# Convolution and state-space block: the load of shifted rows moved behind a store on the same DMA queue

## The chip, the cores and the metric

One core of one Trainium2 chip. The metric is the device time of one execution in microseconds (us); of several runs the median is given. The engines are TensorE (PE), VectorE (DVE), ScalarE (ACT), GpSimd (POOL) and SyncE (SP). Here SP does no arithmetic: it waits for semaphores and issues the kernel's DMAs, all in one program order.

## The reference

Input x has the shape (4, 64, 256, 256), f32. Two layers follow each other, each a residual over a group norm of 32 groups.

```python
def _L0_conv_ref(x, w_in, w_dw, fft_weight, w_out):
    h = jnp.einsum('oi,bihw->bohw', w_in, x)              # 64 -> 3*170 channels
    gate, x_sp, x_fr = jnp.split(h, 3, axis=1)
    sp = depthwise 3x3 convolution of x_sp with w_dw, 'SAME'
    fr = per 8x8 patch: irfft2(rfft2(x_fr) * fft_weight)
    fused = jax.nn.gelu(gate, approximate=False) * (sp + fr)
    return jnp.einsum('oi,bihw->bohw', w_out, fused)
...
x = x + _L0_conv_ref(_gn(x), ...)
# layer 1: two S5 state-space blocks over the pixels, one along the rows
# and one along the columns, each with layer norms and a small matrix product,
# joined by a 128 -> 64 product
x = x + _L1_conv_ref(_gn(x), ...)
```

## The kernel before

For each of the four batch images the kernel runs layer 0 (`l0_*`), then the column direction and the row direction of layer 1 (`pa_*`, `pb_*`). Each engine has a program of its own, and semaphores join them. The change is in layer 0 alone, in SP's program `l0_sp`.

Layer 0 works on 64 tiles per image (`NT`); tile t is half of strip st = t // 2, which is 8 image rows by 256 columns. A pair of tiles thus makes one strip, and SP's loop runs over 32 strips. The steps that matter here:

- `load_raw` brings a strip of x with its border rows into `raw`, twice (two partition halves, one shifted by a column), 640 KB each. `load_xt` brings the same pixels patch by patch into `XT`.
- ACT's `p1(t)` (L1135) adds the mean and rounds into `P[t % 2][0]`; DVE's `p2(t)` (L1143) makes the remainder in `P[t % 2][1]`. Together they are the tile `PP[t % 2]`, in two-part precision.
- `load_h_rows(t)` copies rows of `PP[t % 2]` from the lower 64 partitions to all of `HH[t % 2]`, from on-chip memory to on-chip memory: two DMAs of 585 KB, 4680 B per row. It waits for `p2` of tile t and for the last use of the buffer, `gate42` of tile t-2. The semaphore is `h0` or `h1`.
- PE uses `HH` for the convolution (`conv`, L868), for `pointwise` (L882) and for `gate42` (L889). The first use of tile t+1's `HH` is `pointwise(t + 1, 0)`, in the loop's turn for tile t, where `h_there` waits for both DMAs. PE's order in a turn is fixed: `gate`, `conv(t, 0)`, `forward(t + 2)`, `conv(t, 1)`, `finv(t)`, `point(t + 1, 0)`, `gate42(t)`, `pointwise(t + 1, 0)`, `pointwise(t + 1, 1)`, `wout(t - 1)`, `pointwise(t + 1, 2)`, `conv(t + 1, 0)`, `point(t + 1, 1)`, `finv42(t)`.
- DVE's `x1(t - 1)` (L1208) adds the product of `wout` to x, into `x1h` (half of the tile `xo`). When both tiles of a strip are there, SP stores `x1h` by rows to `x1h_d`: two DMAs of 256 KB.
- ACT's `columns(st)` (L1029) rearranges a strip of `x1h` by columns into `x1v`, and tells it with the semaphore `x1v`. ACT runs it in turn t = 2st+3, ahead of `ge42(t)`, `uc(t + 1, 0)`, `uc(t + 1, 1)` and `p1(t + 2)`. SP then stores `x1v` to `x1v_d`: four DMAs of 128 KB, in contiguous pieces of 4 rows x 8 columns. Layer 1 reads both tensors back.
- `gn1_sp` brings parts of the next image (`ginb`, L651) for its group norm, at every second strip.

SP's turn for strip st is, in this order: `gn1_sp` at even st; wait for `x1` of the strip; H load of tile 2st+4; XT loads of tiles 2st+6 and 2st+7; raw load of strip st+3; x1h stores of st; H load of tile 2st+5; wait for `x1v`; x1v stores of st. For t of 64 or more `load_h_rows` and `load_xt` do nothing, and the raw load ends with strip 31. All the DMAs above go to the same queue.

Of the kernel before, what the change touches and what calls it, by code (L numbers as in the profile page):

```python
# [110 lines left out]
def build(nc, a, NB):  # L111
# [534 lines left out]
    def gn1_sp(e, b, k):  # L646
        if k >= 2:
            e.wait_ge(sem["gn1b"], 16 * b + k - 1)
        for h in range(2):
            src = a["x"][b, :, 128 * h + 8 * k:128 * h + 8 * k + 8, :].rearrange("c h w -> c (h w)")  # L650
            e.dma_start(gin[b > 0][k % 2][64 * h:64 * h + 64, :], src).then_inc(sem[f"gin{k % 2}"], 16)  # L651
# [48 lines left out]
    def sth_there(e, b, st):  # L700
        e.wait_ge(sem[f"sth{st % 2}"], 32 * (16 * b + st // 2 + 1))

    def stv_there(e, b, st):
        e.wait_ge(sem[f"stv{st % 2}"], 64 * (16 * b + st // 2 + 1))
# [4 lines left out]
    def load_h_rows(e, b, t):  # L709
        if t >= NT:  # L710
            return
        e.wait_ge(sem["p2"], NT * b + t + 1)
        if t >= 2:
            e.wait_ge(sem["gate42"], NT * b + t - 1)
        for p in range(2):
            e.dma_start(HH[t % 2][64 * p:64 * p + 64, :, :].bitcast(F32),
                        PP[t % 2][0:64, :, 130 * p:130 * p + 1170].bitcast(F32)).then_inc(sem[f"h{t % 2}"], 16)

    def load_raw(e, b, st):
        lo, hi = (1 if st == 0 else 0), (9 if st == 31 else 10)  # L720
        for h in range(2):
            e.dma_start(raw[st % 3][64 * h:64 * h + 64, lo:hi, 1 - h:257 - h],
                        a["x"][b, :, 8 * st - 1 + lo:8 * st - 1 + hi, :]).then_inc(sem[f"raw{st % 3}"], 16)

    def load_xt(e, b, t):
        if t >= NT:
            return
        if t >= 3:
            e.wait_ge(sem["fa"], NT * b + t - 2)
        elif b:  # L730
            e.wait_ge(sem["fa"], NT * b)
        e.dma_start(XT[t % 3][:], a["xT"][b, t]).then_inc(sem[f"xt{t % 3}"], 16)
# [4 lines left out]
    def ahead_0(e, b):  # L737
        if b:
            e.wait_ge(sem["X"], 16 * phase(b - 1, 0) + NG)
            e.dma_start(LW[:], lw_d).then_inc(sem["lw"], 16)  # L740
        load_raw(e, b, 0)
        load_xt(e, b, 0)
        e.dma_start(Rfwd[:], a["k_Rfwd"]).then_inc(sem["rt"], 16)
        e.dma_start(Rblk[:], a["k_Rblk"]).then_inc(sem["rt"], 16)
        e.dma_start(R42[:], a["k_R42"]).then_inc(sem["rt"], 16)

    def l0_sp(e, b):
        if not b:
            ahead_0(e, b)
            load_h_rows(e, b, 0)  # L750
            load_xt(e, b, 1)
            load_raw(e, b, 1)
            load_h_rows(e, b, 1)
            load_xt(e, b, 2)
            load_raw(e, b, 2)
            load_h_rows(e, b, 2)
        for t in (3, 4, 5):
            load_xt(e, b, t)
        if b:
            store_rows(e, b - 1, NG - 2)  # L760
        if b + 1 < NB:
            if b:
                e.wait_ge(sem["finh"], M * b)
            gn1_sp(e, b + 1, 0)
        load_h_rows(e, b, 3)
        for st in range(32):
            if b and st == 1:
                store_rows(e, b - 1, NG - 1)
            if b + 1 < NB and st % 2 == 0 and st < 30:
                gn1_sp(e, b + 1, st // 2 + 1)  # L770
            e.wait_ge(sem["x1"], NT * b + 2 * st + 2)
            load_h_rows(e, b, 2 * st + 4)
            load_xt(e, b, 2 * st + 6)
            load_xt(e, b, 2 * st + 7)
            if st + 3 < 32:
                e.wait_ge(sem["p2"], NT * b + 2 * st + 2)
                e.wait_ge(sem["p1"], NT * b + 2 * st + 2)
                load_raw(e, b, st + 3)
            for p in range(2):
                e.dma_start(x1h_d[b, p, :, 8 * st:8 * st + 8, :], x1h[st % 2][:, p, :, :]).then_inc(sem[f"sth{st % 2}"], 16)  # L780
            load_h_rows(e, b, 2 * st + 5)
            if st == 31:
                e.wait_ge(sem["x1va"], b + 1)
                e.wait_ge(sem["x1vp"], b + 1)
            else:
                e.wait_ge(sem["x1v"], 31 * b + st + 1)
            for p in range(2):
                for v in range(2):
                    e.dma_start(x1v_d[b, :, p, :, v, 4 * st:4 * st + 4, :].rearrange("k c h w -> c k h w"),
                                x1v[st % 2][:, :, p, v, :, :]).then_inc(sem[f"stv{st % 2}"], 16)  # L790
        for st in (30, 31):
            sth_there(e, b, st)
            stv_there(e, b, st)
        e.wait_ge(sem["fi42"], NT * (b + 1))
        ahead_a(e, b, 1)
# [489 lines left out]
    def ahead_a(e, b, d):  # L1285
        f = phase(b, d)
        if not d:
            e.wait_ge(sem["yd"], M * f)
        load_x(e, b, d, 0)
        load_x(e, b, d, 1)  # L1290
        if not d:
            e.wait_ge(sem["y"], M * f)
        for p in range(2):
            e.dma_start(Bwr[:, p, :].bitcast(F32), kc_d[d, p, :, 0:1024]).then_inc(sem["kB"], 16)
        if not d:
            e.wait_ge(sem["X"], NG * f)
        e.dma_start(TBi[:].rearrange("p a b -> p (a b)"), tb_d[d, :, 0:1024]).then_inc(sem["kTi"], 16)
# [332 lines left out]
    def store_rows(e, b, n):  # L1630
        g = order[n]
        e.wait_ge(sem["il"], M * b + 4 * (n + 1))
        for p in range(2):
            e.dma_start(a["out"][b, :, 16 * g:16 * g + 16, :].rearrange("c (h p) w -> p c h w", p=2)[p],
                        oh[64 * p:64 * p + 64]).then_inc(sem["ost"], 16)
# [332 lines left out]
    def sp(e):  # L1968
        setup_sp(e)
        meeting(e, 1, False)  # L1970
        for b in range(NB):
            l0_sp(e, b)
            for d in (1, 0):
                pa_sp(e, b, d)
                pb_sp(e, b, d)
# [130 lines left out]
```

## Time and profile before

| | |
|---|---|
| median of 3 runs | 9465.56 us (9462.79 to 9468.01) |
| profiled execution | 9465.56 us, its span 9463.8 us |
| PE busy | 8729.7 us, 92% of the span |
| DVE busy | 8174.7 us, 86% |
| ACT busy | 5391.1 us, 57% |
| one layer-0 stage (four in all) | about 1.05 ms, such as 2600 to 3650 us |
| one pair of tiles within it | 32.8 us |

The profile shows one execution. Busy time is given by engine; matmuls are pipelined and their ends modelled. A row of the timeline has its start, its length, the engine, the line of the kernel, the operation, and output <- input; "SPq" is SP's queue, whose rows show how long the issue of a DMA held it. "To landing" is the time from a DMA's issue to its completion. The DMA share is the mean busy share of the core's 16 DMA engines.

### The profile page before, as it was taken

What the parts mean: (1) busy time and instruction counts of PE and PEld (TensorE: products, weight loads), DVE (VectorE), ACT (ScalarE), POOL (GpSimd) and SP (SyncE); (2) the same over time, 40 slices, a digit from 0 to 9 for tenths busy, and PEclk for the clock granted to TensorE, in tenths of its full rate; (3) what the DMA queues carried; (4) which work ended last, traced back from release to release, by engine and by line L of the source; (5) the groups of instructions that cost most, each with busy time, mean ns of one, the idle gap of its engine ahead of it and who ended that gap; (6) DMA issues with size and microseconds to landing.
All of it is one profiled execution on the core that took longest, in us unless ns stands there. A gap on an engine that the chain in (4) does not pass through costs nothing.

```text
span 9463.8 us, 203022 instructions
## 1 busy us (share of the span) xinstructions
PE 8729.7 (92%) x81958; PEld 5940.0 (63%) x81958; DVE 8174.7 (86%) x11463; ACT 5391.1 (57%) x8539; POOL 1616.1 (17%) x1824
## 2 busy tenths in 40 slices
PE   1899989999899998998989999899998999889998
PEld 1577755656577775665657777465565777656565
DVE  7799989888799998888869999887886999898886
ACT  0455556566655555556765555645675555565666
POOL 0000003333300001232420000223341000023333
PEclk9899999999999999999999999999999999999999
DMA  4788876585688887558568888756666777675755
GB/s 109 169 177 181 179 171 219 178 253 154 166 178 177 183 178 208 181 170 252 163 165 181 179 182 168 237 159 207 201 179 148 165 165 164 151 227 178 250 161 154
DMA packets 1370032, 1719.03 MB, mean 182 GB/s; under 512 B 849788, under 2 KB 1081356, under 8 KB 1283852
## 3 DMA queue, kind: packets, MB, share of 16 engines
q1 hardware_dynamic: 1369100, 1706.04, 71.1%
q8 instruction: 653, 10.70, 0.5%
q14 instruction: 279, 2.29, 0.1%
HBM read 852.77 MB, written 514.86 MB: 145 GB/s over the span
## 4 chain that ended last, share of the span: by engine, by line
PE 79%; DVE 11%; issue 4%; ACT 2%; DMA 2%; SPq 1%; POOL 1%; DVEq 0%; ACTq 0%; POOLq 0%
PE ps L868 16%; PE ps L1781 15%; PE ps L1794 7%; PE ps L1805 5%; PE ps L882 4%; PE ps L832 3%; PE ps L1429 3%; PE ps L901 3%; PE ps L916 3%; PE ps L931 3%; PE ps L862 2%; PE ps L842 2%; PE ps L934 2%; PE ps L889 2%; DVE S L1563 2%
## 5 line engine op out<-in xcount | busy, mean ns | idle before, releaser
L1174 DVE SCALAR_TENSOR_TENSOR F<-U,LW,F 106x512 f32<-106x512 f32 x2048 | 1538.0, 751 | 63.6
L1781 PE MATMUL ps<-fp,Dwr 128*128 128x512 f32 x6144 | 1549.2, 401 | 1.7 <-DVE tt L1549 1.7
L1781 PEld LDWEIGHTS ps<-fp,Dwr 128*128 128x128 f32 x6144 | 1115.4, 188 | 618.0 <-ACT x L1870 291.3
L868 PE MATMUL ps<-P,WP 128*128 128x512 f32 x3072 | 922.7, 423 | 55.5 <-DMA H<-P 54.4
L1870 ACT ACTIVATE x<-ps,cst 128x512 f32<-128x512 f32 x512 | 351.8, 687 | 1038.3 <-PE ps L1794 1034.2
L1794 PE MATMUL ps<-XP,Cwr 128*128 128x512 f32 x3072 | 805.2, 399 | 82.4 <-DVE XP L1916 82.4
L1042 ACT ACTIVATE xr<-P 64x1024 fp32r<-64x1024 f32 x512 | 544.3, 1063 | 476.8 <-DVE P L1143 463.1
L868 PE MATMUL ps<-H,WP 128*128 128x512 f32 x3072 | 811.5, 399 | 0.0
L1927 DVE SCALAR_TENSOR_TENSOR x<-fx,g,x 128x512 f32<-128x512 f32 x512 | 383.0, 748 | 470.0 <-ACT x L1870 469.6
L1429 PE MATMUL ps<-fp,Bwr 128*128 128x512 f32 x3072 | 776.1, 403 | 1.2 <-DVE tt L1549 0.6
L1746 POOL TENSOR_TENSOR ah<-tW,ah 128x256 f32<-128x256 f32 x512 | 590.0, 1178 | 993.4 <-DVE tW L1934 992.1
L1003 ACT ACTIVATE G<-ps 106x512 f32<-106x512 f32 x256 | 153.3, 599 | 1038.6 <-PE ps L889 1038.6
L1092 POOL TENSOR_SCALAR xo<-xo 64x512 f32<-64x512 f32 x4 | 6.0, 1500 | 4310.8 <-DVE xo L1208 4310.8
L1794 PEld LDWEIGHTS ps<-XP,Cwr 128*128 128x128 f32 x3072 | 584.8, 191 | 229.8 <-issue 97.2
L1429 PEld LDWEIGHTS ps<-fp,Bwr 128*128 128x128 f32 x3072 | 582.0, 193 | 220.2 <-issue 99.0
L868 PEld LDWEIGHTS ps<-H,WP 128*128 128x128 f32 x3072 | 578.1, 188 | 148.0 <-issue 1.9
L1736 POOL TENSOR_TENSOR av<-tW,av 128x512 f32<-128x512 f32 x256 | 481.8, 1887 | 1093.1 <-DVE tW L1934 1093.1
L868 PEld LDWEIGHTS ps<-P,WP 128*128 128x128 f32 x3072 | 546.2, 192 | 177.7 <-DMA H<-P 56.7
L1805 PE MATMUL ps<-x,ctq 64*64 64x512 f32 x2048 | 551.6, 615 | 10.2 <-DVE x L1927 9.7
L1808 PE MATMUL ps<-x,Wq 64*64 64x512 f32 x2048 | 551.3, 615 | 0.0
L1019 ACT ACTIVATE U<-ps 106x390 f32<-106x390 f32 x768 | 381.0, 496 | 249.6 <-PE ps L882 238.6
L1152 DVE TENSOR_TENSOR Z<-ps,LW 128x680 f32<-128x680 f32 x512 | 440.9, 861 | 89.3 <-PE ps L832 81.6
(302 smaller groups left out, 17719.2 us busy)
## 6 DMA issues: line engine op xcount, KB each, us to landing
H<-P SPq DMA_DIRECT2D x512, 585.0 KB, 7.3
raw<-x SPq DMA_DIRECT2D x240, 640.0 KB, 9.4
fx_d<-fx SPq DMA_DIRECT2D x112, 1024.0 KB, 6.6
fl_d<-fp SPq DMA_DIRECT2D x112, 1024.0 KB, 7.0
fp<-fl_d SPq DMA_DIRECT2D x112, 1024.0 KB, 6.3
fx<-fx_d SPq DMA_DIRECT2D x112, 1024.0 KB, 5.4
XT<-xT SPq DMA_DIRECT2D x256, 256.0 KB, 7.4
x1h_d<-xo SPq DMA_DIRECT2D x256, 256.0 KB, 9.2
```

The costliest lines, as they stand in the source:

```text
L868: e.matmul(ps[2 + i][:], w(pw_, W_CONV + 128 * j, 128), m, start=(j == 0 and pw_ == 0 and px == 0), stop=False)
L1042: ins = e.activation(xr[t % 2][hf], src, ACT.Copy)
L1152: e.tensor_tensor(Z[t % 2][:, 4 * h:4 * h + 4, :].rearrange("q (j p) h -> q j (p h)", j=2), ps67[:, :, 0:2 * HID], Wt.unsqueeze(1).to_broa ...
L1174: ins = e.scalar_tensor_tensor(o, u, wd[0:106, i:i + 1], o, ALU.mult, ALU.add)
L1429: ins = e.matmul(o[:], Bwr[:, w, 128 * (2 * s + j):128 * (2 * s + j) + 128], fp[g % 2][x][:, s, :], start=(s == 0 and w == 0 and x == 0), ...
L1736: e.tensor_tensor(o, t, o, ALU.add).then_inc(sem["finv"], 1)
L1746: ins = e.tensor_tensor(o, t, o, ALU.add)
L1781: ins = e.matmul(bank(m)[:], Dwr[:, w, c:c + 128], fq[n % 2][x][:, s2, :], start=(s2 == 0 and w == 0 and x == 0), stop=False)
L1794: ins = e.matmul(bank(m)[:], Cwr[:, w, c:c + 128], XP[x][:, j, :], start=False, stop=(j == 1 and w == 1))
L1805: ins = e.matmul(ps[2][hf, :], ctq[hf, hf], X2[m % 2][hf, :], start=True, stop=True)
L1808: ins = e.matmul(ps[6 + m % 2][other, :], Wq[hf, hf], X2[m % 2][hf, :], start=True, stop=True)
L1927: e.scalar_tensor_tensor(X2[m % 2][:], fi[n % 2][:, s, :], g1[:, d:d + 1], X2[m % 2][:], ALU.mult, ALU.add).then_inc(sem["x2"], 1)
```

## The change

The call that loads the H rows of tile 2st+5 is moved from ahead of the wait for `x1v` to behind the x1v stores. Nothing else is touched.

```diff
@@ -778,7 +778,6 @@
                 load_raw(e, b, st + 3)
             for p in range(2):
                 e.dma_start(x1h_d[b, p, :, 8 * st:8 * st + 8, :], x1h[st % 2][:, p, :, :]).then_inc(sem[f"sth{st % 2}"], 16)
-            load_h_rows(e, b, 2 * st + 5)
             if st == 31:
                 e.wait_ge(sem["x1va"], b + 1)
                 e.wait_ge(sem["x1vp"], b + 1)
@@ -788,6 +787,7 @@
                 for v in range(2):
                     e.dma_start(x1v_d[b, :, p, :, v, 4 * st:4 * st + 4, :].rearrange("k c h w -> c k h w"),
                                 x1v[st % 2][:, :, p, v, :, :]).then_inc(sem[f"stv{st % 2}"], 16)
+            load_h_rows(e, b, 2 * st + 5)
         for st in (30, 31):
             sth_there(e, b, st)
             stv_there(e, b, st)
```

## Rows read from the trace of the kernel before

**Rows 1.** The page: busy time by engine, and the DMA queue in use.
```profile
PE 8729.7 (92%) x81958; PEld 5940.0 (63%) x81958; DVE 8174.7 (86%) x11463; ACT 5391.1 (57%) x8539; POOL 1616.1 (17%) x1824
...
q1 hardware_dynamic: 1369100, 1706.04, 71.1%
```
**Rows 2.** Windows, most of one layer-0 stage and one pair: busy, clock, DMA share, GB/s.
```profile
2662.00:3614.00 952.00, 951.23 (x12243) 692.20 (x12242) 913.54 (x1281) 524.55 (x815) 0.00 (x0) 1.00 0.84 177
...
2973.50:3006.30 32.80, 32.80 (x424) 23.89 (x423) 31.49 (x45) 18.02 (x29) 0.00 (x0) 1.00 0.78 163
```
**Rows 3.** Waits from 2680 to 3570 us: total us, times, longest us.
```profile
ACT G L1003 <- PE ps L889: 225.4, 54, 5.3
...
DVE xo L1208 <- PE ps L934: 16.9, 52, 0.3
```
**Rows 4.** Timeline of SP's queue over the pair of st = 11.
```profile
3013.48 2.08 SPq L780 DMA_DIRECT2D x1h_d<-xo  x2
3021.93 1.30 SPq L716 DMA_DIRECT2D H<-P  x2
3023.58 8.24 SPq L789 DMA_DIRECT2D x1v_d<-xo  x4
3031.86 1.46 SPq L651 DMA_DIRECT2D ginb<-x  x2
3038.37 3.15 SPq L716 DMA_DIRECT2D H<-P  x2
```
**Rows 5.** Timeline of ACT and DVE in the same pair.
```profile
3010.83 2.20 ACT L1029 ACTIVATE xo<-xo 64x512 f32<-64x512 f32 x4
...
3020.35 1.56 DVE L1143 SCALAR_TENSOR_TENSOR P<-raw,ga,P 128x1300 fp32r<-128x1300 f32 x1
```
**Rows 6.** Timeline of PE: first use of an odd tile's H, two pairs.
```profile
3032.27 1.24 PE L882 MATMUL ps<-H,WP 128*106 128x390 f32 x6
...
3327.11 1.06 PE L882 MATMUL ps<-H,WP 128*106 128x390 f32 x5
```
**Rows 7.** The H loads of these two pairs: issue, and us to landing.
```profile
L716 SPq DMA_DIRECT2D H<-P x2: 631/632/632, 3021.9 to 3022.6; - x2
...
DMA to landing us min/median/max: 5.3/6.4/7.5
...
L716 SPq DMA_DIRECT2D H<-P x2: 632/632/632, 3316.8 to 3317.4; - x2
...
DMA to landing us min/median/max: 5.0/6.5/7.9
```
**Rows 8.** Windows over the pair of st = 11; the last two columns are DMA's.
```profile
3014.50:3022.00 7.50, 7.50 (x94) 5.04 (x83) 7.10 (x11) 3.30 (x6) 0.00 (x0) 1.00 0.97 219
3022.00:3023.20 1.20, 1.20 (x7) 0.99 (x6) 1.20 (x2) 1.19 (x2) 0.00 (x0) 1.00 0.49 186
3023.20:3029.60 6.40, 6.40 (x57) 4.80 (x55) 6.19 (x11) 3.40 (x6) 0.00 (x0) 1.00 0.98 196
3029.60:3033.80 4.20, 4.20 (x93) 3.07 (x93) 4.17 (x7) 1.28 (x3) 0.00 (x0) 1.00 1.02 149
```
**Rows 9.** DMA packets by size, 3023.2 to 3029.4 and 3029.6 to 3034.
```profile
DMA packets 286, 1.24 MB, mean 199 GB/s; under 512 B 22, under 2 KB 22, under 8 KB 285
...
DMA packets 4010, 0.65 MB, mean 148 GB/s; under 512 B 3993, under 2 KB 3993, under 8 KB 3993
```
**Rows 10.** DMA from 3634.5 to 3640 us, x1v stores alone: packets, MB, share of 16 engines.
```profile
q1 hardware_dynamic: 4157, 0.52, 63.7%
```
**Rows 11.** Timeline of SP's queue at the end of a layer-0 stage.
```profile
3598.45 5.19 SPq L780 DMA_DIRECT2D x1h_d<-xo  x2
3613.03 1.31 SPq L716 DMA_DIRECT2D H<-P  x2
...
3633.97 2.99 SPq L789 DMA_DIRECT2D x1v_d<-xo  x4
```
**Rows 12.** Waits over the whole span: PE for H loads.
```profile
PE ps L868 <- DMA H<-P: 54.4, 4, 18.4
```

## The prediction

> **What bounds the kernel now.** I read the page's shares first [rows 1]: TensorE (PE) is busy 92% of the span and VectorE (DVE) 86%, which only says that the stages differ. The change lies in layer 0, so I took one layer-0 stage by itself [rows 2]. From 2662 to 3614 us PE is busy 951.23 of 952.00 us, at full granted clock; a single pair of tiles takes 32.8 us and PE is busy in all of it. "Busy" for PE is modelled, so I checked it with the waits of that stretch [rows 3]: ScalarE (ACT) waits for PE (225.4 us), DVE waits for PE (16.9 us), and no row has PE waiting for an engine or a DMA (its weight load has short waits, under matmuls that still run). So in this stage PE sets the pace: it can't be made faster by moving a DMA, and a wait put in front of one of its matmuls is added in full. DVE, busy 913.54 of 952 us, has little spare either, and it already waits for PE's `wout` ahead of `x1`.
>
> The third view is SyncE's (SP) queue over one pair, and what the 16 DMA engines do under it [rows 4, 8, 9]. All of this traffic goes over one queue, q1 [rows 1]. The DMA engines are 0.97, 0.98 and 1.02 busy in three of four successive slices of the pair: there is a standing backlog, and what is issued later is served later. The packet sizes show that it is served in order: from 3023.2 to 3029.4 there are 22 packets under 512 B among 286 (rows of H, 4680 B), although x1v stores were being issued from 3023.58 on; from 3029.6 on 3993 small ones go. The x1v store is the one transfer here that is cut into 128 B pieces (4 rows x 8 columns of f32).
>
> **The change, part by part.** It removes and adds nothing; it moves the H load of tile 2st+5 past a wait for `x1v` and past four x1v stores on SP.
>
> *The wait.* In the pair shown (st = 11) the `x1v` copies end at 3010.83 + 2.20 = 3013.03 [rows 5], before the x1h stores are issued (end 3013.48 + 2.08 = 3015.56) [rows 4]. The H load needs p2 of its tile, which ends at 3020.35 + 1.56 = 3021.91, and ACT's order puts `columns(st)` ahead of the `p1` which that p2 needs. The wait is thus over before the H load could go: 0 us, and it can't become longer than p2's.
>
> *SP's time to issue.* Now: H at 3021.93, then the four stores, 8.24 us. After: stores from 3015.56; if they again take 8.24 us, they end at 3023.80, and the first H load goes 1.9 us later than now. Behind it on SP stand the ginb loads of the next pair (now 3031.86) and the wait for `x1` (next H at 3038.37), both far away: 0 us.
>
> *The DMA engines' time.* This is the price. Four stores alone, at the end of the batch, take 63.7% of sixteen engines over 5.5 us [rows 10]: 0.637 x 5.5 = 3.50 us of all engines. Now they run after H's packets (3029.6 to 3033.8); after the change they run between x1h and H. Part of them goes into the gap between these two, 3022 to 3023.2 at a share of 0.49 [rows 8]: 0.51 x 1.2 = 0.61 us. Low bound of H's delay: 3.50 - 0.61 = 2.9 us. High bound: 4.2 us, the wall time in which the stores are now served, with their stragglers and no gap used. I take 3.2 (3.50, with half of the gap used, since the gap is partly the time from H's issue at 3021.93 to its first packets and partly stragglers of x1h). The 1.9 us of later issue lies inside this delay, not on top.
>
> A figure of the Trainium skill (DMA: Bandwidth & Descriptors, Specifications) speaks against so high a price: a fabric ceiling of 435 GB/s, by which 4 x 128 KB would take 1.2 us, less than the slack below, and the sum would be no change. The same table warns that transfers under 512 B miss line rate; the row shows about 0.52 MB in 3.50 us, some 150 GB/s, so the row decides.
>
> *What of it H can bear.* H's second half is issued at 3022.6 and lands 7.5 us later, 3030.1 [rows 7]. PE's first use is `pointwise`, L882 at 3032.27 [rows 6]: slack 2.2 us. In another pair, whose load lands later: 3327.11 - (3317.4 + 7.9) = 1.8 us. I take the middle, 2.0.
>
> *The stall.* 3.2 - 2.0 = 1.2 us per pair, in front of L882. Bounds: 2.9 - 2.2 = 0.7 and 4.2 - 1.8 = 2.4. What follows on PE is in fixed order (`pointwise`, `wout`, `finv42`), and DVE's `x1` waits for `wout`; so `x1`, the next p2 and the next H load all move by the stall. The next pair starts in the same relation, and the stall comes again instead of being absorbed once.
>
> *How often.* `load_h_rows(2st+5)` does something for st = 0 to 29. At st = 29 there is no raw load, and H is issued at 3613.03 with the x1h stores out since 3603.64 [rows 11]; the stores then drain before H, no stall. 29 x 4 batches = 116 pairs. At the last two steps the H load is none and the order is as now.
>
> *The other side of the move.* H of even tiles and the ginb loads no longer stand right behind the x1v stores (the even H issue takes 3.15 us at 3038.37 [rows 4]). PE doesn't wait for these: over the whole kernel PE waits for H four times, 54.4 us [rows 12], none of it in the stretch of [rows 3]. Gain 0.
>
> **Sum.** 116 x 1.2 = 139 us. The profiled execution took 9465.56 us (span 9463.8), which is also the median, so 9465.6 + 139 = 9605 us. By the bounds: 116 x 0.7 = 81, 9547 us; 116 x 2.4 = 278, 9744 us.
>
> **Rivals.**
> *A. Hidden anyway, no change (9466 us).* The stores may slip into idle DMA time, or H may run beside them. It decides if H's delay stays under its slack, 1.8 to 2.2 us. For it: the bytes are few (0.5 MB beside 1.2 MB of H), and the stores are issued 8 us earlier. Against it: the slice ahead of H has 0.97 share and only 0.61 us of gap [rows 8]. The page's 435 GB/s would lead here; the trace so far shows a third of that. The Trainium skill (DMA: Bandwidth & Descriptors, "Queues, rings and completion order") also says that a later transfer may finish its write before an earlier one on an engine; H could then land before stragglers of the stores. The packet rows show it starting behind them, so that would save little.
> *B. A heavier stall.* SP's issue is itself slowed by a backlog: the even H issue took 3.15 us, the four stores took 8.24 us behind H, but 2.99 us with nothing ahead [rows 4, 11]. If the raw loads' backlog holds the stores 1 us longer than 8.24 us, SP is free at 3024.8; if H's first issue is then blocked like that even one (3.15 us less the 0.65 us of a free one), the second starts at 3027.3 and lands 7.5 us later, 3034.8. Stall 3034.8 - 3032.27 = 2.5 us, 290 us in all: 9756 us. It decides if the second H issue starts after some 3026. For it: the stores do follow raw and x1h at once. Against: with no H ahead of them the stores may take the 2.99 us, not 8.24.
> *C. Faster.* If the even H loads or the ginb loads, freed of the stores ahead of them, let PE start sooner. The most that H waits could give is 54.4 us: 9411 us. It decides only if those four waits are for H loads issued behind x1v stores. Against it: the four with weight are the first matmuls of a batch (up to 18.4 us each), before the loop that is changed; and PE is at 951.23 of 952.
>
> **Chances and range.** My forecast (stall of 0.7 to 2.0 us per pair) 0.70; B 0.13; A 0.13; C 0.04. A difference under 0.2% (19 us) can't be told from none here. Slower: forecast and B, 0.83; same: A, 0.13; faster: C, 0.04. The likeliest case's own range is 9547 to 9698. The range of 8 in 10 starts at 9500 (a stall of 0.3 us per pair, between A and the low bound) and reaches to 9765, just past the high bound and B's 9756; left out are A, C and B's far end (0.03), 0.20.
>
> **What the profile after would show.** On SP: x1h, the four x1v stores back to back, then H, then ginb. H's odd load issued near 3024 in this pair's time and landing 3 us later than now. A new row: PE L882 waits for DMA H<-P, some 116 times, 1.2 us each, 140 us in all, in all four layer-0 stages alike; the pair at 34.0 us instead of 32.8. DMA share unchanged in sum, the 128 B packets ahead of H's. The other stages keep their length.
>
> **What would make it wrong.** A slack that is larger than two loads show; stores that drain faster when they stand behind large packets; a stall that PE wins back because its modelled busy time hides idle time; or a second H half held up on SP (B), which would double the price.

## The result, and the profile after

| | before | changed |
|---|---|---|
| median | 9464.17 us (9460.82 to 9468.01) | 9680.22 us (9671.85 to 9687.74) |
| profiled span | 9463.8 us | 9674.9 us |

The changed kernel takes 1.023 times as long (95% interval 1.0218 to 1.0243), 216 us more. The forecast was slower by 139 us.

The page of the changed kernel: the busy times and the queue (before: [rows 1]), the chain of work that ended last, and the group in which a new wait has come up. The last fence is the chain before:

```profile
PE 8792.1 (91%) x81958; PEld 5941.5 (61%) x81958; DVE 8178.5 (85%) x11463; ACT 5402.5 (56%) x8539; POOL 1604.1 (17%) x1824
...
q1 hardware_dynamic: 1369100, 1706.04, 68.9%
...
PE 51%; SPq 19%; DMA 11%; DVE 11%; issue 4%; ACT 2%; POOL 0%; DVEq 0%; ACTq 0%; POOLq 0%
...
L882 PE MATMUL ps<-H,WP 128*106 128x390 f32 x2304 | 514.6, 350 | 158.3 <-DMA H<-P 155.6
```
```profile
PE 79%; DVE 11%; issue 4%; ACT 2%; DMA 2%; SPq 1%; POOL 1%; DVEq 0%; ACTq 0%; POOLq 0%
```

The packets of the queue are the same to the last one; only their order differs. A wait of PE for H loads has come up, at L882, the line that the prediction named. The chain shows how such a wait looks: SP's queue (1% before, now 19%) and DMA (2%, now 11%) stand in it beside PE.

The waits of the changed kernel over the whole span (total us, times, longest us; before: [rows 3, 12]):

```profile
PEld ps L882 <- DMA H<-P: 209.5, 117, 3.2
...
PE ps L882 <- DMA H<-P: 155.6, 114, 2.8
...
DVE xo L1208 <- PE ps L934: 290.8, 236, 4.9
...
PEld ps L868 <- DMA H<-P: 52.7, 4, 15.8
```
Before, over the whole span:
```profile
DVE xo L1208 <- PE ps L934: 77.5, 236, 1.1
```

117 waits, one for each of the 116 pairs that were counted and one more; the four long ones at the batch starts are as before. DVE's wait for PE ahead of `x1` has grown from 77.5 to 290.8 us: the stall is handed on. All of the added time lies in the four layer-0 loops, but not in equal parts: from p2 of tile 5 to p2 of tile 63 they took 54, 63, 54 and 43 us longer.

One pair of the changed kernel: the timeline of SP's queue, then its two H issues with their landing, then the timeline of ACT, DVE and PE around them (before: [rows 4 to 7]):

```profile
3054.23 1.47 SPq L722 DMA_DIRECT2D raw<-x  x2
3055.75 2.12 SPq L780 DMA_DIRECT2D x1h_d<-xo  x2
3057.91 9.62 SPq L788 DMA_DIRECT2D x1v_d<-xo  x4
3067.63 1.43 SPq L716 DMA_DIRECT2D H<-P  x2
```
```profile
L716 SPq DMA_DIRECT2D H<-P x2: 619/694/770, 3067.6 to 3068.3; - x2
...
DMA to landing us min/median/max: 5.6/6.7/7.7
```
```profile
3053.19 2.19 ACT L1029 ACTIVATE xo<-xo 64x512 f32<-64x512 f32 x4
...
3062.72 1.56 DVE L1143 SCALAR_TENSOR_TENSOR P<-raw,ga,P 128x1300 fp32r<-128x1300 f32 x1
...
3073.83 0.96 PE L889 MATMUL ps<-H,WP 128*106 128x512 f32 x3
3076.08 1.32 PE L882 MATMUL ps<-H,WP 128*106 128x390 f32 x6 [1.28 <-DMA H<-P]
```

Read it against p2's end, 3064.28. The copies to columns were over at 3055.38, so SP goes on to the stores without waiting. They hold it for 9.62 us, until 3067.53, 3.3 us beyond p2. The second H load is issued at 3068.3 and lands 7.7 us later, at 3076.0, which is 11.7 us behind p2; before it was 8.2 us. PE starts at 3076.08.

The DMA engines in the same pair (windows; the last three columns are granted clock, DMA share, GB/s; before: [rows 8]):

```profile
3064.20:3066.00 1.80, 1.80 (x15) 1.44 (x10) 1.73 (x4) 1.63 (x2) 0.00 (x0) 1.00 1.14 234
3066.00:3067.00 1.00, 1.00 (x6) 0.76 (x6) 1.00 (x2) 0.98 (x2) 0.00 (x0) 1.00 0.19 30
3067.00:3069.50 2.50, 2.50 (x41) 1.82 (x40) 2.43 (x6) 1.96 (x5) 0.00 (x0) 1.00 0.69 96
3069.50:3075.20 5.70, 5.29 (x95) 3.71 (x93) 5.56 (x8) 0.41 (x2) 0.00 (x0) 1.00 0.98 217
```

The stores are served from about 3064.2 to 3069.5, 5.3 us of wall time, though the engines need 3.5 us for them: from 3066 to 3067 the share is 0.19. The engines partly run dry while SP still has stores and H loads to issue.

### The profile page after: what moved, and what is told of

Read it like the earlier page. It is cut to its first block, busy times and chain, and to the rows that moved or that the text cites. A ratio compares the mean times of both kernels' runs of the same rounds, so it can differ in the third digit from the quotient of the medians.

```text
span 9674.9 us, 203022 instructions
## 1 busy us (share of the span) xinstructions
PE 8792.1 (91%) x81958; PEld 5941.5 (61%) x81958; DVE 8178.5 (85%) x11463; ACT 5402.5 (56%) x8539; POOL 1604.1 (17%) x1824
## 3 DMA queue, kind: packets, MB, share of 16 engines
q14 instruction: 279, 2.29, 0.1%
## 4 chain that ended last, share of the span: by engine, by line
PE 51%; SPq 19%; DMA 11%; DVE 11%; issue 4%; ACT 2%; POOL 0%; DVEq 0%; ACTq 0%; POOLq 0%
PE ps L1781 14%; SPq L788 11%; DMA H<-P 10%; PE ps L1794 7%; PE ps L1805 5%; PE ps L868 5%; PE ps L1429 3%; PE ps L882 3%; SPq L780 2%; SPq L732 2%; DVE S L1563 2%; SPq L722 2%; PE ps L1355 2%; PE ps L1388 2%; PE ps L931 2%
## 5 line engine op out<-in xcount | busy, mean ns | idle before, releaser
L882 PE MATMUL ps<-H,WP 128*106 128x390 f32 x2304 | 514.6, 350 | 158.3 <-DMA H<-P 155.6
L1208 DVE TENSOR_TENSOR xo<-ps,raw 64x512 f32<-64x512 f32 x512 | 351.9, 687 | 294.4 <-PE ps L934 290.8
```

Source lines behind the costliest of these rows:

```text
L882: ins = e.matmul(ps[(0, 1, 5)[k]][0:106, 0:390], w(pw_, W_U, 106), HH[t % 2][:, px, 390 * k:390 * k + 390], start=(pw_ == 0 and px == 0), ...
```

## The experiments

Throughout, "landing" is the second H load of an odd tile, counted from the end of its p2, as the mean over the 116 pairs of the profiled execution. Before it is 8.32 us, with PE's L882 starting at 10.35; in the changed kernel 11.81. Every kernel was timed in rounds with the kernel before.

Theory 1 is that of the forecast: H waits for the DMA engines' time of what is ahead of it, has some 2 us to spare, and what goes beyond is paid in every pair. In form 1a part of the delay is time in which the engines run dry, in 1b all of it is DMA time. The rivals: the wait for `x1v` (2); SP, held by issuing the stores (3, called 1c in run 10); the order on SP whatever the pieces (4); a late issue that is made up again (5); a larger slack (6).

**1. Only the wait ahead of H.**
```diff
-            for p in range(2):
-                for v in range(2):
...
             load_h_rows(e, b, 2 * st + 5)
+            for p in range(2):
+                for v in range(2):
...
```
(against the changed kernel)

> SP waits for x1v, then loads H of tile 2st+5, then makes the four x1v stores: only the wait is ahead of H. Theory 1 (the stores ahead of H cost, the wait is long over): H is issued within 0.1 us of p2 as before, no PE wait at L882, 0 us against before. Rival 2 (the wait for x1v holds H back): most of the 211 us of the change stays, PE L882 waits on H some 116 times.

Measured: 9461.16 us beside 9463.39, ratio 1.0 (0.999 to 1.0009). H is issued 0.07 us behind p2, landing 8.34 us. The wait is free; the whole cost is in the stores.

**2, 3. Two and three of the four stores ahead of H.**
```diff
             for p in range(2):
                 for v in range(2):
+                    if 2 * p + v == 2:
+                        load_h_rows(e, b, 2 * st + 5)
...
-            load_h_rows(e, b, 2 * st + 5)
```
Both are edits against the changed kernel; the other run has 3 in place of 2.

> Two of the four x1v stores ahead of H, two behind it. Theory 1 (H is late by the DMA engines' time of what is ahead, 0.875 us per store, and has 1.8 us to spare): delay 1.2 to 1.8 us, stall 0 to 0.2 us, 0 to 25 us over before. Rival 3 (having any store ahead costs, as it holds SP's queue while the raw load drains): about half of the change or more, 105 us up.

> Three of the four x1v stores ahead of H. Theory 1: delay 2.1 to 2.6 us, stall 0.3 to 0.8 us per pair, 35 to 95 us over before. Rival 3 (the third and fourth store are the ones that SP is held up by, 2.9 and 4.7 us, with DMA engines idle between): three ahead cost nearly as much as four, 150 to 211 us.

Measured: two ahead 9465.5 us, ratio 1.0004 (0.9995 to 1.0014), landing 9.59 us. Three ahead 9514.49 us beside 9463.39, ratio 1.0056 (1.0041 to 1.0071), 51 us, landing 10.54 us. PE's waits for H (total us, times, longest us), first with two ahead, then with three:

```profile
PEld ps L883 <- DMA H<-P: 12.6, 19, 1.8
```
```profile
PEld ps L883 <- DMA H<-P: 68.7, 82, 1.9
```

Half of the change costs nothing, three quarters cost a quarter of it: there is a slack that has to be used up first. A fixed price for any store ahead of H is ruled out. The landing moves by 1.27 us for the first two stores, by 0.95 for the third and by 1.27 for the fourth.

**4. The x1h stores moved behind H as well.**
```diff
-            for p in range(2):
-                e.dma_start(x1h_d[b, p, :, 8 * st:8 * st + 8, :], x1h[st % 2][:, p, :, :]).then_inc(sem[f"sth{st % 2}"], 16)
...
             load_h_rows(e, b, 2 * st + 5)
+            for p in range(2):
+                e.dma_start(x1h_d[b, p, :, 8 * st:8 * st + 8, :], x1h[st % 2][:, p, :, :]).then_inc(sem[f"sth{st % 2}"], 16)
```
(against the changed kernel)

> As the changed kernel, but the two x1h stores are moved behind the H load too: raw, four x1v stores, H, x1h. Theory 1 (what is ahead of H counts by its DMA time, whichever it is): x1h's 1.5 us of DMA time leaves the path, H's delay falls from 3.5 to some 2.0 us, stall 0.2 to 0.5 us, 25 to 60 us over before. Rival 3 (the x1v stores hold SP until they are in the queue, 9 us): the stores still end 9 to 10 us after they start, at most 2 us earlier than in the changed kernel, and 100 us or more stay.

Measured: 9494.94 us beside 9463.39, ratio 1.0035 (1.0022 to 1.0049), 32 us. The four stores took longer to issue (mean 9.99 us, 9.25 in the changed kernel), but started 2.0 us earlier. Landing 10.37 us: 1.44 us are won back. That is about x1h's DMA time (128 packets of 187 ns, a mean taken in one pair of the changed kernel, on sixteen engines: 1.5 us), but also near the 1.3 us by which H was issued earlier. The second H DMA, the one that lands last, was issued 1.41 us earlier and took as long to land as in the changed kernel (7.88 against 7.91 us), so on the trace the gain comes by SP's issue; that x1h's DMA time stands behind it isn't shown.

**5. The same bytes in large pieces.**
```diff
-            for p in range(2):
-                for v in range(2):
-                    e.dma_start(x1v_d[b, :, p, :, v, 4 * st:4 * st + 4, :].rearrange("k c h w -> c k h w"),
-                                x1v[st % 2][:, :, p, v, :, :]).then_inc(sem[f"stv{st % 2}"], 16)
+            for j in range(4):
+                e.dma_start(x1v_d[b, st // 2, st % 2].rearrange("c v h w -> c (v h w)")[:, 512 * j:512 * j + 512],
+                            xo[st % 2][64:128, 512 * j:512 * j + 512]).then_inc(sem[f"stv{st % 2}"], 16)
```
(against the changed kernel; it leaves out the column order that layer 1 reads, as the pieces go to other places of `x1v_d`)

> As the changed kernel (four x1v stores ahead of H), same bytes, but each store writes 64 pieces of 2 KB instead of 1024 of 128 B, to other places of x1v_d (so the column order that layer 1 reads is not the reference's). Theory 1 (the stores cost by the DMA time of their small pieces): at the 87 ns of a 2 KB piece the four take 1.4 us of the sixteen engines, H's delay is within its slack, 0 to 15 us over before. Rival 4 (the order on SP costs, whatever the pieces): 150 to 211 us over before.

Measured: 9456.91 us beside 9465.59, ratio 0.9992 (0.9982 to 1.0001). SP's queue in one pair:

```profile
3010.62 1.95 SPq L780 DMA_DIRECT2D x1h_d<-xo  x2
3012.61 2.70 SPq L787 DMA_DIRECT2D x1v_d<-xo  x4
3019.12 1.31 SPq L716 DMA_DIRECT2D H<-P  x2
```

The order is that of the changed kernel and the bytes are the same; the issue takes 2.70 instead of 9.62 us, H goes at p2, landing 8.78 us. The whole price goes with cutting 128 KB into 1024 pieces of 128 B; the places that the pieces go to changed too, which this run doesn't tell apart from their size.

**6, 7. H issued late with no store ahead.**
```diff
+            if 2 * st + 5 < NT:
+                e.wait_ge(sem["ge"], 2 * (NT * b + 2 * st + 4) + 2)
             load_h_rows(e, b, 2 * st + 5)
```
The order is that of the kernel before; `ge` and `xr` are semaphores of ACT's later steps. In the other run the added wait is `e.wait_ge(sem["xr"], NT * b + 2 * st + 6)`.

> The order of the kernel before, with H of tile 2st+5 held back by a wait for ACT's second ge of tile 2st+4, some 3.3 us after p2; no store is ahead of it. Theory 1 (H has about 1.8 us to spare and every us beyond that is paid at each pair): H lands 3.3 us later, stall 1.5 us, 175 us over before. Rival 5 (a late issue is made up, as the DMA queue is then empty; it is the stores' traffic that costs): under 60 us.

> As the run before this one, but H is held back by ACT's rows of tile 2st+5 (xr), some 2.2 us after p2. Theory 1: H lands 2.2 us later, stall 0.4 us, 45 us over before (20 to 80). Rival 5: 0. Rival 6 (the slack is larger than 2 us and the rest of the change's price is something else): 0.

Measured: with `ge`, H is issued 3.36 us behind p2, landing 11.62; 9638.4 us beside 9465.59, ratio 1.0188 (1.0171 to 1.0205), 173 us. With `xr`, 2.25 us behind p2, landing 10.51; 9504.28 us, ratio 1.0044 (1.0029 to 1.0059), 39 us. PE's waits for H, first with `ge`, then with `xr`:

```profile
PEld ps L884 <- DMA H<-P: 201.9, 130, 2.6
```
```profile
PEld ps L884 <- DMA H<-P: 67.7, 132, 2.1
```

So a late landing costs though no store is ahead, and nothing of the stall is made up.

**8. The stores on ACT's own queue.**
```diff
             ins.then_inc(sem["x1v"], 1)
+            e.wait_ge(sem["x1v"], 31 * b + st + 1)
+            for p in range(2):
+                for v in range(2):
...
```
Against the kernel before. These are the same four stores, issued by ACT; on SP those of strip 31 alone are left.

> The order of the kernel before on SP, but the x1v stores of strips 0 to 30 are issued by ACT on its own DMA queue, right behind its copies, 8 us before H is issued. Theory 1 (the DMA engines' time is what H waits for): the stores share the engines with raw and x1h ahead of H; H is issued at p2 and delayed by up to 2.9 us, stall 0 to 1.1 us, 0 to 130 us over before. Rival 3 (it is SP that is held up by the stores): H as before, 0 us over before. If ACT is held up by its own issues, p1 and p2 move and PE waits for them instead.

Measured: 10408.88 us beside 9465.59, ratio 1.1001 (1.0985 to 1.1018), 943 us. The last sentence of the expectation is what happened, and far more than thought. ACT's timeline in one pair, then PE's wait from 2700 to 3600 us:

```profile
3009.89 10.76 ACTq L1032 DMA_DIRECT2D x1v_d<-xo  x4
3020.76 0.60 ACT L1001 ACTIVATE G<-ps 106x512 f32<-106x512 f32 x1 [10.89 <-issue]
```
```profile
PE ps L880 <- ACT G L1001: 102.2, 19, 6.4
```

PE hardly waits for H here (0.6 us in all); it waits for ACT, which issued DMAs for 10.76 us in place of computing, and PE's granted clock was at half for 774 us of the four loops (0 before). Because of that the run doesn't settle the question that it was made for.

**9. Each store cut in two.**
```diff
             for p in range(2):
                 for v in range(2):
-                    e.dma_start(x1v_d[b, :, p, :, v, 4 * st:4 * st + 4, :].rearrange("k c h w -> c k h w"),
-                                x1v[st % 2][:, :, p, v, :, :]).then_inc(sem[f"stv{st % 2}"], 16)
+                    for k in (slice(0, 8), slice(8, 16)):
+                        e.dma_start(x1v_d[b, k, p, :, v, 4 * st:4 * st + 4, :].rearrange("k c h w -> c k h w"),
+                                    x1v[st % 2][:, k, p, v, :, :]).then_inc(sem[f"stv{st % 2}"], 16)
```
Against the changed kernel; the wait for these stores counts to twice as much.

> The changed kernel with each x1v store cut into two of half the size: eight stores of 512 pieces of 128 B ahead of H, same bytes and same number of pieces. Theory 1a (H's delay of 3.5 us is 2.9 us of DMA time and 0.6 us in which the engines run dry, as a store is only let in when there is room for the whole of it): with smaller stores the dry time shrinks, H lands up to 0.6 us earlier, 215 us fall to 140 to 180 us over before. Theory 1b (all of the delay is the pieces' DMA time): no change, 200 to 230 us over before. Rival 3 (each issue has a cost of its own): more than 230 us.

Measured: 9843.4 us beside 9464.24, ratio 1.0403 (1.0386 to 1.0421), 379 us: worse than either form of theory 1, so both fail here, and rival 3's "more than 230 us" is what came. The timeline of SP's queue in one pair, then the windows of the same pair (last columns: clock, DMA share, GB/s):

```profile
3067.70 2.41 SPq L780 DMA_DIRECT2D x1h_d<-xo  x2
3070.15 10.59 SPq L789 DMA_DIRECT2D x1v_d<-xo  x8
3080.84 1.25 SPq L716 DMA_DIRECT2D H<-P  x2
```
```profile
3077.50:3079.50 2.00, 2.00 (x10) 1.61 (x9) 1.97 (x5) 1.95 (x4) 0.00 (x0) 1.00 0.68 108
3079.50:3082.00 2.50, 2.50 (x40) 1.80 (x39) 2.43 (x5) 1.35 (x3) 0.00 (x0) 1.00 0.42 57
```

The pieces are as many as before, yet the issue takes 10.65 us in the mean instead of 9.25, and H is issued 4.45 us behind p2 (3.02 in the changed kernel). The engines are at 0.42 ahead of H, so they wait for SP. The landing, 12.60 us, is that of a late issue: from the second H issue on it took 7.49 us, no more than in run 6 with no store ahead (7.58).

**10. The stores a turn later, ahead of the raw load.**
```diff
             load_xt(e, b, 2 * st + 7)
+            if st:
+                store_columns(st - 1)
             if st + 3 < 32:
...
```
Against the kernel before. `store_columns(st - 1)` is the wait for x1v and the four stores of strip st-1, which no longer stand behind the H load; the raw load, the x1h stores and H follow as before.

> The order of the kernel before, but the four x1v stores of strip st-1 are made in turn st between the XT loads and the raw load. The same 3.5 us of DMA time thus joins the backlog ahead of the odd H load, but SP is through with it long before p2. Theory 1b (H waits for the DMA engines' time of what is ahead): H is issued within 0.1 us of p2, its landing moves from 8.3 to some 11.2 us behind p2, stall 1.0 us, 80 to 150 us over before. Theory 1c (H is late because SP is still held by the stores when p2 is over; the half-size stores held it 1.4 us longer and cost 164 us more): H is issued at p2 and lands 8.3 to 9.5 us behind it, 0 to 20 us over before.

Measured: 9699.84 us beside 9462.28, ratio 1.0249 (1.0232 to 1.0266), 238 us. The timeline of SP's queue in one pair, then DVE's p2 on the same clock, then the landing of that H load from its issue at 3036.8 and 3037.5:

```profile
3026.84 5.17 SPq L774 DMA_DIRECT2D x1v_d<-xo  x4
3032.11 1.51 SPq L722 DMA_DIRECT2D raw<-x  x2
3033.66 1.30 SPq L793 DMA_DIRECT2D x1h_d<-xo  x2
3036.84 1.32 SPq L716 DMA_DIRECT2D H<-P  x2
```
```profile
3035.26 1.56 DVE L1149 SCALAR_TENSOR_TENSOR P<-raw,ga,P 128x1300 fp32r<-128x1300 f32 x1
```
```profile
DMA to landing us min/median/max: 9.8/10.9/11.9
```

SP is free in time and H goes at p2, in all pairs (0.03 us in the mean). Still it lands at 11.80 us, as in the changed kernel (11.81), since it takes 11.1 us from issue to landing instead of 7.6. The backlog alone is enough for the delay; theory 1c, by which H lands at 8.3 to 9.5 us when SP is free, falls. The cost is above the 80 to 150 us of theory 1b, which took the landing at 11.2 us and had no term for PE's clock and for the batch ends (both below).

All kernels in the order of their landing; the wait is PE's weight load for H at `pointwise`:

| kernel | H issued behind p2 | landing | wait for H, times | over before |
|---|---|---|---|---|
| before | 0.03 | 8.32 | 1.6, 2 | |
| 1, wait only | 0.07 | 8.34 | 1.5, 1 | -2 |
| 5, large pieces | 0.03 | 8.78 | 0.5, 1 | -9 |
| 2, two ahead | 0.03 | 9.59 | 12.6, 19 | 2 |
| 4, x1h behind | 1.71 | 10.37 | 48.7, 81 | 32 |
| 7, late by xr | 2.25 | 10.51 | 67.7, 132 | 39 |
| 3, three ahead | 2.01 | 10.54 | 68.7, 82 | 51 |
| 6, late by ge | 3.36 | 11.62 | 201.9, 130 | 173 |
| 10, before raw | 0.03 | 11.80 | 215.6, 113 | 238 |
| changed | 3.02 | 11.81 | 209.5, 117 | 216 |
| 9, half stores | 4.45 | 12.60 | 301.6, 117 | 379 |

The cost goes by the landing, not by what was moved. The issue in the table is that of the first of H's two DMAs; the second lands last. Counted from p2, the second is issued at 0.71 us before, at 2.00 and 2.94 with two and three stores ahead (the first H DMA is then held itself), at 3.91 in the changed kernel and at 5.11 in run 9. From there to its landing it takes 7.5 to 7.9 us in every kernel of the table but runs 5 (8.08) and 10 (11.10). So in most of these kernels a late landing is a late second issue; run 10 is the one that shows the backlog by itself.

Between run 6 and the changed kernel the cost rises by more than the landing does: run 6 has no stretch at half clock in its loops, the changed kernel has 19 and run 10 has 20 (see below). Run 10 costs 22 us more than the changed kernel at the same landing; 14 us of it are at the batch ends, where its last stores go later and PE waits 35.2 instead of 21.1 us for the first `xin` loads of layer 1.

## Why the prediction was right, and where it was short

*PE sets the pace and a wait is paid in full.* Right. Runs 6 and 7 put a pure lateness in, and it came out at every pair.

*The wait for x1v costs nothing.* Right: run 1.

*What of it H can bear, 2.0 us.* Right. In the mean of all pairs L882 starts at 10.35 us and H has landed at 8.32: 2.03 us. Run 2 uses 1.27 of it and costs 2 us.

*The number of pairs, 116; nothing gained by the even H loads.* Right: 117 waits, and no run was faster beyond its interval.

*SP's time to issue: the stores again take 8.24 us, and H goes 1.9 us later.* Wrong. They take 9.25 us in the mean (9.62 in the pair shown), and H goes 3.0 us later. The 8.24 us were read behind an H load (7.74 us in the mean of the pairs before); behind the raw load and the x1h stores it is more. This is the first half of rival B, the stores held 1 us longer, and its point of decision, a second H issue near 3026 on the old pair's clock, is nearly reached: 3021.91 + 3.91 = 3025.8. B's other half, H's first issue blocked for another 2.5 us, didn't come: the second H issue follows the first by 0.89 us (0.68 before). By runs 6 and 7 a lateness of that size is costly even without stores.

*The DMA engines' time: H is 3.2 us later.* This is the term that was mis-sized: 11.81 - 8.32 = 3.49 us, between its bounds of 2.9 and 4.2. I had credited half of the gap of [rows 8]. Run 10, with SP free in time, has 3.48 us too, the whole 3.50 us of [rows 10], so neither kernel shows a net gain from the gap. In the changed kernel two delays of nearly the same length lie side by side: the backlog (run 10: enough by itself) and SP's late issue (run 6: 3.36 us late lands at 11.62).

The prediction laid SP's lateness inside the engines' delay with room to spare; on the trace it nearly fills it: the second H issue is 3.20 us later than before (3.91 - 0.71), and only 0.3 us are added behind it (7.91 against 7.61 us to landing). Yet in run 10, with SP free in time, the landing is no earlier. That the two are of one length was not worked out in the prediction, so that the delay came out near 3.2 us with SP's term off by 1.1 us is partly luck. Whether SP is held only because of the backlog is argued from 2.99 us with nothing ahead [rows 11] against 9.25 here, not shown. Run 9 shows what happens when SP's is the longer one.

*The Trainium skill's 435 GB/s (DMA: Bandwidth & Descriptors, Specifications).* Rival A, to which it would have led, falls: H's delay of 3.49 us is more than its 2.03 us to spare, and the 128 B pieces go at some 150 GB/s [rows 10]. That transfers under 512 B miss line rate, by the same table, agrees with run 5: same bytes, same order, 2 KB pieces, and 216 us become none.

*What the sum lacked.* PE's clock. In the first pair of batch 1 PE stood idle for 1.80 us ahead of L882, and then this followed (the windows before and from the restart, then the timeline of the matmuls):

```profile
2722.60:2726.00 3.40, 1.60 (x20) 0.82 (x13) 3.37 (x6) 0.60 (x1) 0.00 (x0) 1.00 0.94 209
2726.00:2729.40 3.40, 3.40 (x10) 1.52 (x9) 0.65 (x1) 1.99 (x3) 0.00 (x0) 0.51 0.73 194
```
```profile
2725.78 2.08 PE L882 MATMUL ps<-H,WP 128*106 128x390 f32 x6 [1.80 <-DMA H<-P]
2727.80 1.88 PE L931 MATMUL ps<-F,LW 128*64 128x512 f32 x4
```

For 3.4 us the granted clock is half, 1.2 in place of 2.4 GHz. L882 takes 2.08 instead of 1.24 us [rows 6], L931 1.88 instead of 1.08: 1.64 us lost on top of the stall. The trace has 19 such stretches inside the four loops, at 1.64 us each some 31 us; the loops of before and of runs 1 to 7 have none. With that the account closes: the start of L882 has moved from 10.35 to 11.86 us behind p2, 1.51; a restarted L882 takes 0.08 more (1.32 against 1.24); 116 x 1.59 = 184, and 31 make 215 us, beside 211 us by the spans.

So the forecast of 139 us was right in direction, place and count, and 77 us short, which took it near the upper end of its own range: some 35 us by H's delay (0.3 x 116), 9 by the restart, 31 by the clock. The same account gives run 9: L882 starts 2.29 us later, (2.29 + 0.08) x 116 = 275, and 62 stretches at half clock make 102, in sum 377 beside 379 us. And run 10: (1.57 + 0.08) x 116 = 191, 33 by 20 stretches and 14 at the batch ends, in sum 238 beside 238 us.

## What to carry to other kernels

- When an engine has no idle time and its inputs come over a queue with a standing backlog, look up how long each load lands before its use. Here it was 2 us, and a move that adds less DMA time than that is free (run 2), while one that adds more is paid at every turn of the loop.
- Count a store by its pieces, not by its bytes, and read its issue time off the trace: 128 KB in 1024 pieces held the issuing engine for over 2 us each in a backlog. Such stores belong behind the urgent load, and not on an engine that computes.

## What was not expected of the hardware

- Issuing stores in small pieces while the DMA engines have a backlog holds the issuer, whichever queue it uses: 9.62 us for four stores on SP, and 10.76 us on ACT, on a queue that only those stores use, while SP's raw and x1h transfers were under way. Four stores with nothing ahead take 2.99 us [rows 11], four of large pieces 2.70 us.
- Cutting the same 4096 pieces into eight DMAs instead of four made the issue longer (10.65 against 9.25 us) and cost 163 us more, 92 of them in waits for H (301.6 against 209.5 us). The rest is the size of what the clock takes: 62 stretches at half clock in the loops instead of 19, at 1.64 us each 71 us more. One stage of that kernel, from 2697 to 3820 us, has a mean granted clock of 0.97, where most of one before has 1.00 [rows 2].

```profile
2697.00:3820.00 1123.00, 1053.52 (x13102) 750.92 (x13100) 977.22 (x1369) 565.05 (x873) 0.00 (x0) 0.97 0.76 161
```
